# Attention stage in 1024-column instructions, with the value matmuls issued one block later

## The diff under test

The seven single PSUM banks become three pairs of 1024 columns and one single bank, and z gets two buffers of 1024 columns in the place of four of 512. Every elementwise instruction of the score chain now covers two tiles (one pair), so a group is two pairs. The value matmuls and the tail of a block move into a function, `flush_attnv`, that is called for a block after the groups of the next block have been issued; the last block is flushed at the end. The other stages only name the banks in another way.

```diff
--- before.py
+++ after.py
@@ -150,6 +150,8 @@
     OT = SBA("oT", [128, NM * T], BF16, offset=D0)
     CHZ = [SBA(f"chz{i}", [128, 512], F32, offset=D0 + 32768 + 2048 * i)
            for i in range(2)]
+    ZP = [SBA(f"zp{i}", [128, 1024], F32, offset=D0 + 32768 + 4096 * i)
+          for i in range(2)]
     CHT = [SBA(f"cht{i}", [128, 512], F32, offset=D0 + 36864 + 2048 * i)
            for i in range(2)]
@@ -183,7 +185,11 @@
-    PB = [nc.alloc_psum_tensor(f"pb{i}", [128, 512], F32) for i in range(7)]
+    PBP = [nc.alloc_psum_tensor(f"pbp{i}", [128, 1024], F32) for i in range(3)]
+    PBS6 = nc.alloc_psum_tensor("pbs6", [128, 512], F32)
+    PB = [PBP[i // 2][:, (i % 2) * 512:(i % 2) * 512 + 512] for i in range(6)]
+    PB = PB + [PBS6[:, :]]
+    PB5AP = PBP[2].ap()[:, 512:1024]
     PT = nc.alloc_psum_tensor("pt", [128, 1024], BF16)
...
@@ -565,18 +571,64 @@
         ebuf_free = [None, None]
-        chain_free = [None, None, None, None]
-        ZSL = [CHZ[0], CHZ[1], CHT[0], CHT[1]]
+        chain_free = [None, None]
         pb5 = [pb_free[5]]
+        pend = [None]
+
+        def flush_attnv(item):
+            h2, Jq2, slot2, njk2, e_pair2 = item
+            voff2 = 64 * (h2 % 2)
+            tav = None
+            for jk in range(njk2):
+                em.wait("pe", [e_pair2[jk // 2], pb5[0], pb6[0]] + vsb_toks)
+                vsl = VSB[:, jk * 1056 + h2 * 66: jk * 1056 + h2 * 66 + 64]
...
+                em.op("pe", lambda e, vsl=vsl, esl=esl, voff=voff2, jk=jk,
+                      njk=njk2: e.matmul(PB5AP[voff:voff + 64, :], vsl, esl,
+                                         start=(jk == 0), stop=(jk == njk - 1),
+                                         tile_position=(0, voff)))
+                tav = em.op("pe", lambda e, osl=osl, esl=esl, jk=jk, njk=njk2:
+                            e.matmul(PBS6[64:65, :], osl, esl,
+                                     start=(jk == 0), stop=(jk == njk - 1),
+                                     tile_position=(0, 64)),
+                            inc=pe if jk == njk2 - 1 else None)
+            ebuf_free[slot2] = tav
+            last_attnv[0] = tav
+            em.wait("dve", tav)
+            tss = em.op("dve", lambda e: e.tensor_copy(
+                out=SSB[64:65, :], in_=PBS6[64:65, :]), inc=dve)
+            em.wait("pe", [tss])
+            trep = em.op("pe", lambda e, voff=voff2: e.matmul(
+                PBS6[voff:voff + 64, :], ONES[64:65, 0:64],
+                SSB[64:65, :], start=True, stop=True,
+                tile_position=(64, voff)), inc=pe)
+            em.wait("act", trep)
+            tl6 = em.sop("act", lambda e, voff=voff2: e.activation(
+                out=REPR[voff:voff + 64, :], in_=PBS6[voff:voff + 64, :],
+                func=AF.Ln))
...
+            pb6[0] = tl6
+            odst = OT[voff2:voff2 + 64,
+                      (h2 // 2) * T + Jq2 * 512:(h2 // 2) * T + (Jq2 + 1) * 512]
+            em.wait("dve", trc2)
+            tot = em.op("dve", lambda e, odst=odst, voff=voff2: e.tensor_mul(
+                out=odst, in0=PB5AP[voff:voff + 64, :],
+                in1=REPR[voff:voff + 64, :]), inc=dve)
+            pb5[0] = tot
+            ot_tok[0] = tot
+
@@ -671,155 +723,127 @@
                 for Jq in range(NJB):
                     slot = (h * NJB + Jq) % 2
                     njk = 4 * Jq + 4
-                    e_toks = []
-                    for sub0 in range(0, njk, 4):
-                        sub = list(range(sub0, min(sub0 + 4, njk)))
...
-                        for jk in sub:
-                            bank = jk % 5
-                            em.wait("pe", [pb_free[bank]] + rope_toks)
-                            em.op("pe", lambda e, bank=bank, rb=rb, jk=jk, Jq=Jq:
-                                  e.matmul(
-                                      PB[bank][:, :],
-                                      R1K[rb:rb + 32, jk * 128:(jk + 1) * 128],
-                                      R1Q[rb:rb + 32, Jq * 512:(Jq + 1) * 512],
...
+                    npair = njk // 2
+                    e_pair = []
+                    for ps0 in range(0, npair, 2):
+                        subp = [p for p in (ps0, ps0 + 1) if p < npair]
+                        tsc_t, tsq_t, tu1_t, tu_t, trc_t, tmin_t = ({}, {}, {},
+                                                                    {}, {}, {})
...
+                        for p in subp:
+                            pp = p % 2
+                            em.wait("pe", [pb_free[2 * pp], pb_free[2 * pp + 1]]
+                                    + rope_toks)
+                            tsc = None
+                            for half in range(2):
+                                jk = 2 * p + half
+                                bview = PB[2 * pp + half]
+                                em.op("pe", lambda e, bv=bview, rb=rb, jk=jk, Jq=Jq:
+                                      e.matmul(
+                                          bv,
+                                          R1K[rb:rb + 32, jk * 128:(jk + 1) * 128],
+                                          R1Q[rb:rb + 32, Jq * 512:(Jq + 1) * 512],
+                                          start=True, stop=False,
+                                          tile_position=(rb, 0)))
...
+                        for p in subp:
+                            pp = p % 2
+                            z = ZP[pp][:, :]
+                            em.wait("dve", [tsc_t[p], chain_free[pp]])
+                            em.sop("dve", lambda e, pp=pp, z=z, ninv=ninv:
+                                   e.tensor_scalar(
+                                       out=z, in0=PBP[pp][:, :], scalar1=ninv,
+                                       scalar2=1.0 + ATT_EPS,
+                                       op0=ALU.mult, op1=ALU.max))
+                        for p in subp:
+                            pp = p % 2
+                            z = ZP[pp][:, :]
+                            tsq_t[p] = em.sop("dve", lambda e, pp=pp, z=z:
+                                              e.tensor_mul(out=PBP[pp][:, :],
+                                                           in0=z, in1=z))
+                        for p in subp:
+                            pp = p % 2
+                            em.wait("act", tsq_t[p])
...
+                        for p in subp:
+                            z = ZP[p % 2][:, :]
+                            em.wait("dve", trc_t[p])
+                            tmin_t[p] = em.sop("dve", lambda e, z=z:
+                                               e.tensor_scalar_min(
+                                                   out=z, in0=z, scalar1=AW_CLAMP))
+                        for p in subp:
+                            z = ZP[p % 2][:, :]
+                            jk0 = 2 * p
+                            edst = EBUF[slot][:, jk0 * 512:(jk0 + 2) * 512]
+                            em.wait("act", [tmin_t[p], ebuf_free[slot]])
                             tE = em.sop("act", lambda e, z=z, edst=edst: e.activation(
                                 out=edst, in_=z, func=AF.Exp))
-                            if jk // 4 == Jq:
-                                v = jk % 4
+                            if jk0 >= 4 * Jq:
...
+                            chain_free[p % 2] = tE
+                            e_pair.append(tE)
+                    if pend[0] is not None:
+                        flush_attnv(pend[0])
+                    pend[0] = (h, Jq, slot, njk, e_pair)
+        if pend[0] is not None:
+            flush_attnv(pend[0])
```

More of the change, by code:

```diff
@@ L343, in emit_gate @@
             em.wait("dve", tg)
-            tpb = em.sop("dve", lambda e: e.tensor_add(out=lg, in0=PB[6][:, 0:8],
+            tpb = em.sop("dve", lambda e: e.tensor_add(out=lg, in0=PBS6[:, 0:8],
                                                        in1=EBR[:, :]))
@@ L471, in emit_ffn @@
                                        e.tensor_scalar_mul(
-                                           out=d, in0=PB[bank][:, :], scalar1=s),
+                                           out=d, in0=PB[bank], scalar1=s),
                                        inc=dve)
@@ L476, in emit_ffn @@
                                        e.scalar_tensor_tensor(
-                                           out=d, in0=PB[bank][:, :], scalar=s, in1=d,
+                                           out=d, in0=PB[bank], scalar=s, in1=d,
                                            op0=ALU.mult, op1=ALU.add), inc=dve)
@@ L567, in emit_attention @@
                 tv = em.op("dve", lambda e, bank=bank, d=dst: e.tensor_copy(
-                    out=d, in_=PB[bank][:, :]), inc=dve)
+                    out=d, in_=PB[bank]), inc=dve)
                 pb_free[bank] = tv
@@ L579, in emit_attention @@
         qk_free = [[lnxT_tok[0]], [lnxT_tok[0]]]
+        pend = [None]
[6 more added lines that the diff above has]
+                vsl = VSB[:, jk * 1056 + h2 * 66: jk * 1056 + h2 * 66 + 64]
```

(112 more changed lines are left out.)

104 lines of the change are left out of this document (14 added, 90 removed).

## What the kernel has to compute

```python
q0 = jnp.sqrt(kc + jnp.sum(q * q, axis=-1))
k0 = jnp.sqrt(kc + jnp.sum(k * k, axis=-1))
inner = jnp.einsum('bhld,bhsd->bhls', q, k) - q0[..., None] * k0[:, :, None, :]
arg = jnp.maximum(-inner / hyp_k, 1.0 + EPS)
dis = jnp.sqrt(hyp_k) * jnp.arccosh(arg)
attn_weight = 1.0 / (EPS + dis)
attn_weight = jnp.where(causal, attn_weight, -jnp.inf)
attn = jax.nn.softmax(attn_weight, axis=-1)
out = jnp.einsum('bhls,bhsd->bhld', attn, v)
```

## Where the time went without the edit

| | |
|---|---|
| time, median of 3 runs | 13732.47 us (13438.59 to 13871.72) |
| the profiled execution's own time | 13150.42 us |
| span of the slowest core in it | 13148.9 us |
| cores in it | 13031.6 to 13148.9 us, granted clock 0.795 to 0.802 |
| PE busy | 9263.1 us (70%) |
| ACT busy | 4089.1 us (31%) |
| DVE busy | 3748.5 us (28.5% of the span) |
| from 5200 to 8600 us, granted clock | 0.52 to 0.56 |
| from 7000 to 8000 us: PE, DVE, ACT busy | 400.46, 465.49, 652.70 us |

### Profiler output for the unedited kernel

The page is one execution under the profiler, slowest core; times in us unless marked ns, Lnnn a source line. Parts: engine busy times, 40 slices in busy tenths (PEclk is TensorE's granted clock), DMA queues, the critical chain, the costliest instruction groups (busy, mean ns, idle before and its releaser), DMA issues.

```text
span 13148.9 us, 115578 instructions; the slowest of 8 cores (13031.6 to 13148.9 us)
## 1 busy us (share of the span) xinstructions
PE 9263.1 (70%) x37796; PEld 3795.1 (29%) x37796; DVE 3748.5 (29%) x6444; ACT 4089.1 (31%) x6504; POOL 14.5 (0%) x8
## 2 busy tenths in 40 slices
PE   3989989989998044344434334433599999999994
PEld 1434434434443011010101001101244444444441
DVE  4111111121112544444444444444310101010103
ACT  2111111211111226646664664664212121212111
POOL 0000000000000000000000000000000000000000
PEclk9998998999899555555555555555799999999997
DMA  2333332332332100000000000000101011111111
GB/s 62 106 96 94 118 96 86 110 107 94 99 102 94 52 21 0 0 7 0 0 1 6 0 0 7 0 0 31 58 26 51 27 42 36 37 41 35 43 34 67
DMA packets 507600, 621.58 MB, mean 47 GB/s; under 512 B 87684, under 2 KB 349956, under 8 KB 498820
## 3 DMA queue, kind: packets, MB, share of 16 engines
q1 hardware_dynamic: 458628, 454.79, 11.5%
q10 hardware_dynamic: 48384, 159.41, 3.1%
HBM read 454.72 MB, written 159.38 MB: 47 GB/s over the span
## 4 chain that ended last, share of the span: by engine, by line
PE 61%; ACT 17%; DVE 13%; issue 4%; DMA 4%; DVEq 1%; ACTq 0%; SPq 0%
PE pb L459 27%; PE pb L410 26%; DMA pool<-wdnT 3%; DVE pb L722 3%; ACT pb L731 3%; ACT cht L750 2%; ACT chz L750 2%; ACT chz L755 2%; ACT cht L746 2%; ACT cht L755 2%; ACT chz L746 2%; DVE cht L714 2%; DVE chz L714 1%; PE pb L786 1%; PE pb L791 1%
## 5 line engine op out<-in xcount | busy, mean ns | idle before, releaser
L459 PE MATMUL pb<-wdn,HT 128*128 128x512 bf16 x16384 | 3684.8, 388 | 279.2 <-DVE wdn L437 248.7
L410 PE MATMUL pb<-lnxT,wups 128*128 128x512 bf16 x16384 | 3580.7, 382 | 33.0 <-DVE wups L392 33.0
L417 ACT ACTIVATE HT<-pb 128x512 bf16<-128x512 f32 x2048 | 1222.7, 597 | 6087.0 <-PE pb L410 6055.5
L459 PEld LDWEIGHTS pb<-wdn,HT 128*128 128x128 bf16 x16384 | 1611.8, 99 | 2352.3 <-issue 597.2
L410 PEld LDWEIGHTS pb<-lnxT,wups 128*128 128x128 bf16 x16384 | 1611.2, 98 | 1999.1 <-issue 160.3
L476 DVE SCALAR_TENSOR_TENSOR OM<-pb,sparse,OM 128x512 bf16<-128x512 f32 x960 | 721.3, 751 | 4296.9 <-PE pb L459 4296.9
L786 PE MATMUL pb<-ebuf,vsb 128*64 128x512 bf16 x640 | 373.4, 583 | 1296.9 <-DVE ebuf L773 896.4
L689 PE MATMUL pb<-r1q,r1k 32*128 32x512 bf16 x640 | 390.3, 610 | 1001.4 <-DVE chz L739 991.7
L726 ACT ACTIVATE pb<-pb,cbias 128x512 f32<-128x512 f32 x640 | 423.7, 662 | 657.3 <-DVE pb L722 588.4
L392 DVE CAST wups<-pool 128x1024 bf16<-128x1024 f32 x256 | 176.1, 693 | 1430.8 <-PE pb L410 1430.8
L786 PEld LDWEIGHTS pb<-ebuf,vsb 128*64 128x64 bf16 x640 | 79.2, 124 | 1579.1 <-issue 1579.1
(11 more groups left out here) (117 smaller groups left out, 4812.4 us busy)
## 6 DMA issues: line engine op xcount, KB each, us to landing
pool<-wupT SPq DMA_DIRECT2D x256, 512.0 KB, 4.5
pool<-wdnT SPq DMA_DIRECT2D x256, 512.0 KB, 4.6
scrup<-wups ACTq DMA_DIRECT2D x256, 256.0 KB, 2.2
scrdn<-wdn ACTq DMA_DIRECT2D x32, 2048.0 KB, 8.2
wups<-scrup SPq DMA_DIRECT2D x256, 256.0 KB, 2.6
wdn<-scrdn SPq DMA_DIRECT2D x32, 2048.0 KB, 10.6
pool<-x SPq DMA_DIRECT2D x32, 512.0 KB, 3.6
xA<-pool ACTq DMA_DIRECT2D x16, 512.0 KB, 2.6
```

The lines of the kernel that those rows point to most:

```text
L410: "pe", lambda e, bank=bank, bs=bs, m=m, Jb=Jb: e.matmul(PB[bank][:, :], WUPS[bs][:, m * 128:(m + 1) * 128], lnxT[:, m * T + Jb * 512: m * ...
L417: tg = em.op("act", lambda e, bank=bank, k=k, Jb=Jb: e.activation(out=HT[:, k * T + Jb * 512: k * T + (Jb + 1) * 512], in_=PB[bank][:, :], ...
L459: lambda e, bank=bank, n_loc=n_loc, j=j, ws=ws: e.matmul(PB[bank][:, :], HT[:, n_loc * T + j * 128: n_loc * T + j * 128 + 128], WDN[ws][:, ...
```

## Timing with the edit

The kernel now needs 4.4% less time.

The new kernel took 13183.75 us (median of 10 runs, 12658.05 to 13997.85) against 13535.34 us for the kernel before (median of 10 runs, 13216.34 to 14480.85). The ratio is 0.9562, with a 95% interval of 0.9474 to 0.9651. The ratio compares only the executions in which both dies were granted the higher clock, since in the others, of both kernels, one die or both got a lower one.

A forecast was written before the change was run, and what follows sets the result against it. ScalarE's chain was taken to bound the attention: 2.9 us net over 160 groups (about 465 us) plus 110 to 125 us from deferral, some 590 us off the timed median, gave 13140 us, range 12750 to 13400 us.

The forecast's parts named there:

- the 590: Whole kernel: the prediction's total saving in us, all from the attention, 4.5% of the span, taken off the timed median.
- The bound: Attention: ScalarE's chain, with one short handover to VectorE, bounds each 20.34 us group; TensorE and the DMA queues wait.
- The saved fixed time: ScalarE in each attention group: 12 instead of 24 instructions save 10 times 0.20 plus 2 times 0.39, or 2.8 us.
- The saved gaps: Between ScalarE instructions in each attention group: 12 gaps of about 0.1 us go, giving 1.1 us more.
- The coarser handover: Before a group's first Ln: wider scalings and square, and less overlap of the last Exp, cost 1.0 us a group.
- The deferral and the fill: Attention blocks: deferring value matmuls saves 158 us; filling the first pair gives back 0.5 to 1 us each; net 110 to 125.
- The 32 deferred matmuls of a long block: TensorE in the attention: these matmuls should just hide under the next block's chain.
- The way to the other side: Attention: a two-bank PSUM instruction costs over twice a single one; group 0.7 us longer, kernel near 13850 us.

## Afterwards

### Why the prediction was right, and which term was mis-sized

**The main cause.** In the attention a group of four tiles is a chain of ScalarE's work with VectorE's steps between, and a ScalarE instruction has a fixed part that does not grow with its width: it took 629 ns for 512 columns and 1056 ns for 1024, so the second 512 cost 427 ns. Halving the number of instructions cut ScalarE's work in a group of four tiles from 15.8 to 13.0 us and the group from 20.34 to 17.90 us, 160 times. With the wide instructions alone the attention, from the first score matmul to the last multiply into oT, took 3940.5 us instead of 4275.4 us; putting off the value matmuls by one block on top of that brought it to 3775.1 us. Together that is 500 us, and the kernel's ratio of 0.9562 (0.9474 to 0.9651) is that gain within its uncertainty. The gain needs both engines wide: with the value matmuls put off in each case, the attention took 4148.0 us with both narrow, 4054.5 us with ScalarE alone wide, 4284.3 us with VectorE alone wide, and 3775.1 us with both. The Trainium skill's page "VectorE: DVE Perf Modes", in its section on the TRN2 errata, says of the fixed latency that VectorE and ScalarE pay on operands in SBUF that "a single large tile pays it once; many small tiles pay it per-tile". The trace agrees that such a part exists: 0.20 us for a plain ScalarE instruction (629 less 427 ns).

**The number.** The forecast of 13140 us lies 44 us from the measured 13183.75 us, and that is in part luck. It was worked out as 590 us off a median of 13732.47 us; over more runs the kernel before has a median of 13535.34 us, and the two medians lie 352 us apart. The base was about 197 us too high and the step 238 us too large, which nearly cancel. The attention's own 500 us is the fairer measure of the 590.

**The bound: right, but not as simple as said.** The prediction said that ScalarE's chain, with one short handover to VectorE, bounds the stage, and that TensorE and the DMA queues wait. ScalarE does bound it: widening VectorE's instructions alone gave a stretch of 4284.3 us, longer than the 4148.0 us of the same kernel with all instructions narrow. But VectorE is in the chain in more than one place, as the saved gaps show below: with ScalarE wide, taking VectorE back to 512 columns cost 279 us.

**The saved fixed time: right in size.** The prediction took 2.8 us a group for 12 instructions fewer. Measured: 4 x (662 + 582 + 629 + 813 + 629 + 629) = 15.78 us before, 2 x (1088 + 1008 + 1056 + 1240 + 1057 + 1057) = 13.01 us after, so 2.76 us. The first two are the ScalarE instructions on PSUM, before the change:

```profile
L726 ACT ACTIVATE pb<-pb,cbias 128x512 f32<-128x512 f32 x496 | 328.4, 662 | 506.9 <-DVE pb L722 453.7 <-ACT pb L726 1.3
L731 ACT ACTIVATE pb<-pb 128x512 f32<-128x512 f32 x497 | 289.3, 582 | 46.5 <-ACT pb L731 1.5
```

The Trainium skill's page "ScalarE: Activation LUTs" (rules for kernel authors) gives about 0.3 us for each instruction whose bias is a pointer operand (a column of values read by address) and 0.83 ns for each element. The slope agrees (427 ns for 512 columns is 0.83 ns); the fixed part was 0.24 us for the Ln on PSUM with such a bias (662 less 426 ns), 0.20 us without pointer operands and 0.39 us with two.

**The saved gaps: the step that failed.** The prediction said "12 gaps of about 0.1 us give 1.1 us more", and it had no term for a wait inside the group. The time within a group that was not work fell only from 18.05 - 15.78 = 2.27 us to 14.71 - 13.01 = 1.70 us, by 0.57 us. The 12 short gaps did go, but three waits for VectorE had opened inside the group, 0.25 + 0.44 + 0.27 = 0.96 us. Before, the add of the first tile (687 ns) could hide behind the Exps of three more tiles (2.6 us for the four); now an add of 1221 ns has one Exp of 1008 ns to hide behind, and the second square of 1233 ns only the first Ln of 1088 ns. With VectorE put back to 512 columns under a wide ScalarE, the same waits grew to 0.52, 0.70 and 0.53 us and the group to 19.65 us.

**The coarser handover: right in size, for one of its two reasons.** The prediction took off 1.0 us for a longer wait before the first Ln of a group; that wait grew by 0.90 us, from 2.29 to 3.19. Its first reason was that two scalings and a square of 1024 columns stand there in place of four and one of 512. The rows do not show that: from the first scaling to the first Ln it was 7138.99 - 7134.71 = 4.28 us before and 7041.82 - 7037.65 = 4.17 us after. Its second reason was that the last Exp overlaps less, and that is the whole of it: the Exps ran on behind the start of the first scaling for 1.99 us before and for 0.97 us after, since the scaling waits for an Exp that is now half of the group's last step. Before:

```profile
7134.71 1.61 DVE L714 TENSOR_SCALAR chz<-pb,consts 128x512 f32<-128x512 f32 x2 [0.29 <-ACT ebuf L767]
7135.35 1.35 ACT L767 ACTIVATE ebuf<-cht 128x512 bf16<-128x512 f32 x2
```

After:

```profile
7036.42 2.20 ACT L831 ACTIVATE ebuf<-zp 128x1024 bf16<-128x1024 f32 x2
7037.65 2.67 DVE L776 TENSOR_SCALAR zp<-pbp,consts 128x1024 f32<-128x1024 f32 x2 [0.46 <-ACT ebuf L831]
```

The net of a group was therefore 2.44 us instead of 2.9, and 160 groups make 390 us instead of 465. That is 75 of the 90 us by which the attention fell short of the 590 forecast.

**The deferral and the fill: near.** The prediction had 158 us for the wait that putting off the value matmuls takes away, less 0.5 to 1 us for each of 64 blocks to fill the first pair, net 110 to 125 us. What remains of the 500 us behind the groups' 390 is 110 us. Putting them off brought 127 us in the kernel before and 165 us in the wide one. The fill came out smaller than the 0.5 to 1 us said: from the tail's Ln on the row of sums to the first Ln of the next group it was 6.95 us before and 8.03 us after, 1.08 us more for each block, but 0.90 us of that is the coarser handover, which the 160 groups already carry. The prediction did not have the last block, which nothing hides: 17 us once. The 32 deferred matmuls of a long block did hide, since the copy behind them waited for TensorE once in 64 times, at that last block.

**The way to the other side: did not happen.** The prediction's way to a slower kernel was that an instruction on two PSUM banks costs over twice a single one. A ScalarE instruction on two banks costs 1088 ns against 662 on one, the same 426 ns more as in SBUF.

### What to carry to other kernels

Where two engines pass tiles to each other, find which of them bounds a group, count its instructions, and price one at two widths: the fixed part is what widening can give back. Take off at once what coarser pieces cost: less of one engine's last step overlaps with the other's first, and with only two pieces in flight every step at which the other engine is the slower one opens a wait of its own. Here it took both engines wide: a group took 19.65 us with ScalarE alone wide and 20.95 us with VectorE alone wide, against 20.34 us with neither and 17.90 us with both. When work is put off to hide it behind the next piece, count the last piece, which has no next.

Look also at what was not put off. The copy of the sums, its broadcast and the scores of the next block still follow each other, since the broadcast stands ahead of these scores in TensorE's order:

```profile
7076.50 1.93 PE L611 MATMUL pbs<-ssb,ones_s 1*64 1x512 f32 x2 [14.25 <-DVE ssb L608]
7078.36 0.60 PE L746 MATMUL pbp<-r1q,r1k 32*128 32x512 bf16 x1
```

From the first Ln of a block's last group to the first Ln of the next block it was 7086.61 - 7060.07 = 26.54 us in the new kernel, against 17.90 us between groups of one block. An estimate from these two: 8.64 us for each of some 60 blocks, or about 520 us, more than the whole change saved. No run here tests how much of it can be hidden.

### What the runs showed of the hardware that was not expected

TensorE's granted clock rose in the middle of the deferred matmuls. The windows of core 6 of the new kernel (sums for PE, PEld, DVE, ACT and POOL, then PEclk, DMA share, GB/s) show 0.50 while scores and value matmuls follow each other without a pause, and 1.00 from 7057.5 us on:

```profile
7047.00:7057.00 10.00, 9.77 (x21) 2.56 (x21) 3.79 (x5) 8.82 (x8) 0.00 (x0) 0.50 0.01 2
7057.50:7062.00 4.50, 4.50 (x15) 1.30 (x14) 3.54 (x3) 1.69 (x2) 0.00 (x0) 1.00 0.00 0
```

These are the two levels of 1.2 and 2.4 GHz. TensorE had idled 12.97 us before the scores at 7047.23 us and had been busy without a break for about 10 us when the rise came. The start of one value matmul to the next fell from 1.08 to 0.64 us for a tile, so the 24 matmuls of such a block ended earlier than at the lower clock. From 6000 to 7000 us the mean granted clock was 0.54 in the kernel before and 0.57 in the new one.
